# Second cross attention: value bias inside the product, value copy on ScalarE, router choice in fewer VectorE instructions

**Profile.** One profiled execution on the slowest core, in us unless ns is written; L12 is line 12 of the kernel. 1 busy time (PEld: TensorE's weight loads), 2 busy tenths in 40 slices (PEclk: granted clock), 3 DMA queues, 4 the chain that ended last, 5 costly groups with the idle time before them and its releaser, 6 DMA issues. The chain is left out here.

```text
span 1109.1 us, 23452 instructions
## 1 busy us (share of the span) xinstructions
PE 946.8 (85%) x7994; PEld 801.8 (72%) x7995; DVE 579.0 (52%) x1689; ACT 443.2 (40%) x1000; POOL 346.0 (31%) x368
## 2 busy tenths in 40 slices
PE   7999999977888869988839999997899597999990
PEld 5677777756787758877728999995777474888870
DVE  2555555655778867788630000002588551555555
ACT  2555445532777757777511111111333130333320
POOL 2122111001444445445830111110136560344440
PEclk9999999989899888989758999997999798999995
DMA  7098999105343352344129555504333121343428
GB/s 228 9 325 292 414 427 425 62 6 133 93 119 110 102 135 73 110 101 134 60 63 336 175 181 189 185 15 141 132 131 119 76 97 35 116 127 122 127 95 311
DMA packets 80241, 170.06 MB, mean 153 GB/s; under 512 B 10400, under 2 KB 55856, under 8 KB 74000
## 3 DMA queue, kind: packets, MB, share of 16 engines
q1 hardware_dynamic: 63616, 91.05, 26.6%
q0 software_dynamic: 13632, 73.37, 17.2%
q10 hardware_dynamic: 2896, 4.35, 1.2%
HBM read 83.85 MB, written 84.89 MB: 152 GB/s over the span
## 5 line engine op out<-in xcount | busy, mean ns | idle before, releaser
L1536 POOL DMA_INDIRECT ys<-r_all,to x85 | 81.7, 962 | 271.0 <-DVE r_all L1499 161.9
L1458 PE MATMUL bank<-w_all,r_all 128*128 x616 | 146.9, 380 | 0.0
L916 ACT ACTIVATE r_all<-bank,r_all 128x256 f32<-128x256 f32 x256 | 108.8, 482 | 64.4 <-DVE r_all L967 62.9
L1458 PEld LDWEIGHTS bank<-w_all,r_all 128*128 128x128 f32 x616 | 110.6, 190 | 12.0 <-issue 0.4
L1499 DVE COPY r_all<-bank 128x256 f32<-128x256 f32 x23 | 9.8, 425 | 163.9 <-PE bank L1458 163.9
L807 PE MATMUL bank<-ident,r_all 128*128 128x128 f32 x512 | 90.4, 305 | 4.3 <-issue 4.3
L1424 PE MATMUL bank<-r_all,w_all 128*128 128x128 f32 x736 | 88.9, 281 | 5.0 <-DMA w_all<-in_w 5.0
L967 DVE TENSOR_REDUCE r_all<-bank 128x2 f32<-128x512 f32 x128 | 86.3, 681 | 11.4 <-PE bank L797 10.8
L1424 PEld LDWEIGHTS bank<-r_all,w_all 128*128 128x128 f32 x736 | 87.0, 197 | 5.4 <-issue 5.4
L973 POOL TENSOR_TENSOR r_all<-r_all 128x512 f16<-128x512 f32 x64 | 76.0, 1189 | 40.8 <-ACT r_all L923 40.8
L923 ACT COPY r_all<-bank 128x512 f32<-128x512 f32 x128 | 76.0, 594 | 22.6 <-PE bank L807 21.8
(11 more groups left out here) (199 smaller groups left out, 1796.5 us busy)
## 6 DMA issues: line engine op xcount, KB each, us to landing
zs<-z_all POOLq DMA_DIRECT2D x15, 2304.0 KB, 21.6
w_all<-in_w SPq DMA_DIRECT2D x31, 1024.0 KB, 5.0
zs<-z_all POOLq DMA_DIRECT2D x8, 2112.0 KB, 17.3
r_all<-zs SPq DMA_DIRECT2D x62, 144.0 KB, 2.1
w_all<-in_ew SPq DMA_DIRECT2D x12, 640.0 KB, 5.3
w_all<-k_parts SPq DMA_DIRECT2D x16, 384.0 KB, 5.2
q_parts<-w_all SPq DMA_DIRECT2D x24, 128.0 KB, 2.4
k_parts<-w_all SPq DMA_DIRECT2D x8, 384.0 KB, 2.6
```

Of the source, the lines that this page charges most:

```text
L916: ins = act.activation(p[:, h % 2, q, :], s_ps[h % 2][:, q * S:(q + 1) * S], ACT.Exp, bias=nmax[:, h % 2, q:q + 1])
L1458: ins = pe.matmul(y_ps[p][:, 0:D], hT[:, p, i, :], w2[:, bass.ds(e * (MK * D) + i * D, D)], start=(i == 0), stop=(i == MK - 1))
L1536: pool.indirect_dma_start(ys, bass.IndirectOffsetOnAxis(m["to"][:, j:j + 1], 0), y[:, u, :], None).then_inc(y_out[u], 16)
```

**Timings so far.**

| What | us |
|---|---|
| median of 3 runs (1108.25 to 1108.8) | 1108.76 |
| the profiled execution, own time | 1110.85 |
| its span in the profile | 1109.1 |
| busy: PE, PEld, DVE, ACT, POOL | 946.8, 801.8, 579.0, 443.2, 346.0 |

**Reference program.**

```python
def _L1_xattn_ref(image_features, text_features, Wq, bq, Wk, bk, Wv, bv):
    query = einsum('bqi,ih->bqh', image_features, Wq) + bq
    key   = einsum('bkt,th->bkh', text_features, Wk) + bk
    value = einsum('bkt,th->bkh', text_features, Wv) + bv
    weights = softmax(einsum('bqh,bkh->bqk', query, key) * scale)
    return einsum('bqk,bkh->bqh', weights, value)

def _L1_ffn_ref(x, router_W, router_b, ...):          # E = 15 experts, K = 3
    probs = softmax(xt @ router_W + router_b)
    top_p, top_i = top_k(probs, K)
    cw[token, top_i] = top_p                          # gate weights, 0 elsewhere
    # shared expert + sum over experts of cw * expert(x)

x = x + _L0_xattn_ref(_layernorm(x), ctx, ...)
x = x + _L0_ffn_ref(_layernorm(x), ...)
x = x + _L1_xattn_ref(_layernorm(x), ctx, ...)        # the stage "cross1"
x = x + _L1_ffn_ref(_layernorm(x), ...)               # its router runs inside cross1
```

**Patch.** The value bias becomes row 97 of the value product: a row of ones under the context (written by one VectorE memset) meets a row that holds `bv1` under `wv`. The product then holds the biased values, and ScalarE copies them out of the bank behind its query activations, where VectorE added the bias and copied before. In the router the gate weights are the probabilities times the three-hot mask, in one instruction where two instructions (a product over three choices and a sum) stood; the choice number is likewise one `scalar_tensor_tensor` where two stood, and it doesn't wait for the gate weights.

```diff
--- before.py
+++ after.py
@@ -656,15 +656,12 @@
                                            r["atf"][:, 0:n, 0:1].to_broadcast([P, n, E]), ALU.is_equal))
         dve.nop().then_inc(r["oh_ready"], 1)
         return
-    oh, sel = (v[:, 0:n * top, :].rearrange("p (n k) e -> p n k e", k=top) for v in (r["oh"][r["picks"] % 2], r["sel"]))
+    oh = r["oh"][r["picks"] % 2][:, 0:n * top, :].rearrange("p (n k) e -> p n k e", k=top)
     own_step(dve, r, dve.tensor_tensor(oh, index, atf, ALU.is_equal))
     own_step(dve, r, dve.tensor_reduce(r["ohb"][:, t0:t1, :], oh.rearrange("p n k e -> p n e k"), AX, ALU.max))
     dve.nop().then_inc(r["oh_ready"], 1)
-    own_step(dve, r, dve.tensor_tensor(sel, oh, r["best"][:, 0:n, 0:top].unsqueeze(3).to_broadcast([P, n, top, E]), ALU.mult))
-    own_step(dve, r, dve.tensor_reduce(m["cw"][:, t0:t1, 0:E], sel.rearrange("p n k e -> p n e k"), AX, ALU.add))
-    own_step(dve, r, dve.tensor_tensor(sel, oh, r["jx"][:, 0:top].unsqueeze(1).unsqueeze(3).to_broadcast([P, n, top, E]),
-                                       ALU.mult))
-    own_step(dve, r, dve.tensor_reduce(r["dk"][:, 0:n, :], sel.rearrange("p n k e -> p n e k"), AX, ALU.add))
+    own_step(dve, r, dve.tensor_tensor(m["cw"][:, t0:t1, 0:E], r["val"][:, 0:n, :], r["ohb"][:, t0:t1, :], ALU.mult),
+             dve.scalar_tensor_tensor(r["dk"][:, 0:n, :], oh[:, :, 2, :], 2.0, oh[:, :, 1, :], ALU.mult, ALU.add))
     own_step(dve, r, dve.scalar_tensor_tensor(m["dest"][:, t0:t1, 0:E], r["dk"][:, 0:n, :], float(B * S),
                                               m["tokens"][:, t0:t1].unsqueeze(2).to_broadcast([P, n, E]), ALU.mult, ALU.add))
 
@@ -1643,9 +1640,12 @@
                 for dst, name in cross1_weights(m):
                     if name == "ctxT":
                         for f in range(2):
-                            act.dma_start(dst[:, f], a[name][f]).then_inc(m["c1_ctx_in"][f], 16)
+                            act.dma_start(dst[0:CP, f], a[name][f]).then_inc(m["c1_ctx_in"][f], 16)
+                    elif name == "wv1":
+                        act.dma_start(dst[0:CP], a[name]).then_inc(m["c1_w_in"], 16)
+                        act.dma_start(dst[CP:CP + 1, 0, :], a["bv1"].unsqueeze(0)).then_inc(m["c1_w_in"], 16)
                     else:
-                        src = a[name].partition_broadcast(P) if name in ("bv1", "rb") else a[name]
+                        src = a[name].partition_broadcast(P) if name == "rb" else a[name]
                         act.dma_start(dst, src).then_inc(m["c1_w_in"], 16)
             with act.Fori(0, TURNS) as i:
                 for u in range(V):
@@ -1682,9 +1682,9 @@
 
     cv = Carve(m["r"], m["RW"])
     cv.at = MOE_WORDS
-    return [(cv.take(P, KD, D), "wq1"), (cv.take(CP, KC, D), "wk1"), (cv.take(CP, KC, D), "wv1"),
-            (cv.take(P, KD, E1), "rw"), (cv.take(P, 2, KD), "bqk1"), (cv.take(P, D), "bv1"), (cv.take(P, E1), "rb"),
-            (cv.take(CP, 2, KC, S), "ctxT")]
+    return [(cv.take(P, KD, D), "wq1"), (cv.take(CP, KC, D), "wk1"), (cv.take(CP + 1, KC, D), "wv1"),
+            (cv.take(P, KD, E1), "rw"), (cv.take(P, 2, KD), "bqk1"), (cv.take(P, E1), "rb"),
+            (cv.take(CP + 1, 2, KC, S), "ctxT")]
 
 
 def ffn1_buffers(m):
@@ -1708,7 +1708,7 @@
     w = ffn1_buffers(m)
     sw1, sw2, sb1, x3T, cv = w["sw1"], w["sw2"], w["sb1"], w["x3T"], w["carve"]
     got = Carve(m["r"], m["RW"]).take(P, NT, D)
-    wq, wk, wv, rw, bqk, bv, rb, ctxT = (v for v, _ in cross1_weights(m))
+    wq, wk, wv, rw, bqk, rb, ctxT = (v for v, _ in cross1_weights(m))
     bqs, xn, xnT, n3 = cv.take(P, KD), cv.take(P, QT, D), cv.take(P, KD, S), cv.take(P, QT, D)
     qT, kT, v = cv.take(P, KD, S), cv.take(P, KD, S), cv.take(P, QT, D + 1)
     p, pT, x3_now = cv.take(P, QT, S), cv.take(P, QT, S), cv.take(P, KD, S)
@@ -1717,9 +1717,9 @@
     sem = m["sem"]
 
 
-    (kvq_job, att_job, ffn_job, kvq_act, att_act, ffn_act, kvq_dve, att_max, rec_ready, x3_ready, ffn_dve, xn_ready,
+    (kvq_job, att_job, ffn_job, kvq_act, att_act, ffn_act, v_ready, att_max, rec_ready, x3_ready, ffn_dve, xn_ready,
      n3_ready, z_kept, ones_set, w_in) = (sem("c1_" + s) for s in (
-         "kvq_job", "att_job", "ffn_job", "kvq_act", "att_act", "ffn_act", "kvq_dve", "att_max", "rec_ready", "x3_ready",
+         "kvq_job", "att_job", "ffn_job", "kvq_act", "att_act", "ffn_act", "v_ready", "att_max", "rec_ready", "x3_ready",
          "ffn_dve", "xn_ready", "n3_ready", "z_kept", "ones_set", "ffn_w_in"))
     ctx_in = m["c1_ctx_in"]
     row_in, x2_ready = [sem(f"c1_row_in{i}") for i in range(4)], sem("c1_x2_ready")
@@ -1754,7 +1754,7 @@
         if first:
             ge(pe, ctx_in[1 - par], 16 * ((f - (1 - par)) // 2) + 16 if isinstance(f, int) else 8 * (f - (1 - par)) + 16)
             ge(pe, kvq_act, 3 * f)
-            product(pe, kq_ps, S, lambda i, k: tile(wk[:, k], i), lambda i, k: cx[:, k, :], KC).then_inc(kvq_job, 1)
+            product(pe, kq_ps, S, lambda i, k: tile(wk[:, k], i), lambda i, k: cx[0:CP, k, :], KC).then_inc(kvq_job, 1)
         if third:
             ge(pe, n3_ready, t + 1)
             ge(pe, ffn_act, 2 * t)
@@ -1764,7 +1764,7 @@
             transposes(pe, pt_ps, p).then_inc(att_job, 1)
         if third:
             ge(pe, ffn_act, 2 * t + 1)
-            ge(pe, kvq_dve, b + 1 if second else b)
+            ge(pe, v_ready, b + 1 if second else b)
             if 0 <= b - 3 < EARLY:
                 pe_ranks(pe, r, m, b - 3, 2 * (b - 3), 2 * (b - 3) + 2, vl_ps[:, 32:64])
             product(pe, vl_ps, E1, lambda q, k: tile(x3_now[:, k], q),
@@ -1775,7 +1775,7 @@
             transposes(pe, xy_ps, xn).then_inc(kvq_job, 1)
         if second:
             ge(pe, att_act, 2 * b + 2)
-            ge(pe, kvq_dve, b + 1)
+            ge(pe, v_ready, b + 1)
             ge(pe, x3_ready, b)
             for q in range(QT):
                 for kt in range(QT):
@@ -1786,7 +1786,8 @@
             ge(pe, kvq_act, 3 * f + 2)
             product(pe, kq_ps, S, lambda i, k: tile(wq[:, k], i), lambda i, k: xnT[:, k, :], KD).then_inc(kvq_job, 1)
             ge(pe, ffn_dve, b)
-            product(pe, vl_ps, D, lambda q, k: tile(cx[:, k], q), lambda q, k: wv[:, k, :], KC).then_inc(kvq_job, 1)
+            product(pe, vl_ps, D, lambda q, k: tile(cx[0:CP + 1 - k, k], q), lambda q, k: wv[0:CP + 1 - k, k, :], KC)\
+                .then_inc(kvq_job, 1)
 
     def act_turn(act, b, par, first, second, third):
         f, t = b + 1, b - 1
@@ -1819,6 +1820,8 @@
                 ins = act.activation(qT[:, i, :], kq_ps[:, i * S:(i + 1) * S], ACT.Identity, bias=bqs[:, i:i + 1],
                                      scale=D ** -0.5)
             ins.then_inc(kvq_act, 1)
+            ge(act, kvq_job, 4 * f + 4)
+            act.copy(v[:, :, 0:D], vl_ps[:, :].rearrange("p (q d) -> p q d", q=QT)).then_inc(v_ready, 1)
 
     def dve_turn(dve, b, par, first, second, third):
         f, t = b + 1, b - 1
@@ -1865,10 +1868,6 @@
             ln_variance(dve, ln[1], b)
         if 0 <= b - 3 < EARLY:
             dve_slots(dve, r, m, 2 * (b - 3), 2 * (b - 3) + 2)
-        if first:
-            ge(dve, kvq_job, 4 * f + 4)
-            dve.tensor_tensor(v[:, :, 0:D], vl_ps[:, :].rearrange("p (q d) -> p q d", q=QT),
-                              bv.unsqueeze(1).to_broadcast([P, QT, D]), ALU.add).then_inc(kvq_dve, 1)
         if second:
             ge(dve, z_kept, b)
             ge(dve, ffn_job, 2 * b - 1)
@@ -1912,7 +1911,7 @@
             with sp.Fori(0, B // 2 - 1) as i:
                 for par in range(2):
                     sp.wait_ge(kvq_job, i * 8 + (4 * par + 4))
-                    sp.dma_start(ctxT[:, par], a["ctxT"][bass.ds(i * 2 + (par + 2), 1)].rearrange("o p k s -> (o p) k s"))\
+                    sp.dma_start(ctxT[0:CP, par], a["ctxT"][bass.ds(i * 2 + (par + 2), 1)].rearrange("o p k s -> (o p) k s"))\
                       .then_inc(ctx_in[par], 16)
                     words = E1 * KD * HID1
                     part = words // (B - 2)
@@ -1931,7 +1930,7 @@
         @block.tensor
         def _(pe):
             pe.wait_ge(m["c1_w_in"], 16 * 7)
-            pe.wait_ge(ones_set, 2)
+            pe.wait_ge(ones_set, 3)
             turns(pe, pe_turn)
 
         @block.scalar
@@ -1943,6 +1942,7 @@
         @block.vector
         def _(dve):
             dve.wait_ge(m["c1_w_in"], 16 * 7)
+            dve.memset(ctxT[CP:CP + 1, :, 0, :], 1.0).then_inc(ones_set, 1)
             turns(dve, dve_turn)
```

**Outcome.** The edit saved 0.78% of the run time.

The kernel after takes 1100.2 us (median of 4 runs, 1097.86 to 1102.33) against 1108.78 us before (4 runs, 1108.25 to 1109.63). The ratio is 0.9922 with a 95% interval of 0.9901 to 0.9942: 8.6 us less, where 3.7 us were forecast. The profiled executions lie further apart than the medians, with spans of 1096.1 and 1109.1 us; the profile of after is its fastest run, and that of before took 1110.85 us, 2 us above its median. So 13 us are seen in the profiles and 8.6 us in the medians, and the difference has to be placed with care.

The account below looks back on a forecast made before the run. TensorE's queue of 11.9 us per turn and VectorE's lateness bound the second cross attention. Four turns give 2.4 us, the last attention turn 0.8, spared lowered clock 0.5: 3.7 us less, 1105.0 us, range 1101.5 to 1108.0.

Parts of the forecast that it names:

- What binds: Second cross attention: TensorE's own queue takes 11.9 us per turn at full clock; VectorE falls behind once it also chooses experts.
- What VectorE is spared per turn: Second cross attention: 0.69 us for the value copy and 0.8 us for the choice, 1.5 us per turn.
- That ScalarE has room: Second cross attention: ScalarE, busy 4.6 us of 13, does the value copy while it would wait for the maximum.
- The last attention turn: End of the second cross attention: no product to hide behind, so the turn gives 0.8 us.
- After that nothing is gained: Routing block: the last choice waits for TensorE's ranks afterwards and gives nothing.
- the treatment of the lowered clock: Second cross attention: turns at a lowered clock give nearly nothing; smaller TensorE idle time may spare 0.5 us on average.
- VectorE's lateness: Four turns with choices and slots: only what VectorE is late can be gained, 0.6 us each, 2.4 us together.
- what a lowered turn costs: Second cross attention: if the clock is lowered in one or two more turns, each costs about 1.8 us more.

**Why the prediction was wrong.**

The kernel got 8.6 us faster (1108.78 to 1100.2 us) where 3.7 us were forecast. A turn below goes from the score product of one batch to that of the next. The main cause of the 8.6 us is that VectorE's list in a turn of the second cross attention got 1.5 us shorter, so that it is no longer late for the score product; TensorE then waits less, and its clock is no longer lowered to half. With unused VectorE work of the same length put back into the changed kernel it took 1107.84 us again, 0.9994 of the kernel before (0.9978 to 1.0010), and the turns of batches 3 to 6 took 54.77 us, as the 54.63 us before, where the changed kernel takes 48.27 us.

What binds, right. The prediction said that at full clock TensorE's own queue takes 11.9 us per turn, and that VectorE comes late only once it also picks experts. After the change the turns of batches 0 to 3 take 11.86 to 11.88 us, those of batches 4 to 6 12.08 to 12.18 us. The maximum of batch 4 came 1.28 us behind the end of its product before, and 0.08 us after.

What VectorE is spared per turn, right. Forecast were 0.69 us for the value copy and 0.8 us for the choice. The two new instructions take 190 and 183 ns, and from the first instruction that was replaced to the one behind them it is 0.32 us where it was 1.18.

That ScalarE has room, right: its copy takes 587 ns, it waits for the product, and it is over before the exponentials are asked for.

The last attention turn, forecast 0.8 us for the choice alone, gave 1.3 us in the profile up to the first product of the shared expert in the routing block (22.47 to 21.18 us). With only the router's part of the change it gave 0.8 us (21.65 us), and with only the value part 0.4 us (22.05 us), which the prediction had left out. After that nothing is gained, as forecast.

The step that failed is the treatment of the lowered clock. The prediction said that only what VectorE is late can be gained, that turns at full clock would give about 1.3 us each and turns at a lowered clock nearly nothing, and it put 0.5 us on average for a part of the lowered clock spared. Measured, the full-clock turns of batches 3 and 5 gave 0.55 and 0.11 us, and the turns of batches 4 and 6, which had the half clock, 2.77 and 2.93 us, more than the 1.28 and 1.35 us by which VectorE was late in them. It took the half clock as given, and VectorE's lateness as hidden behind it. The order is the other way round: the lateness comes first, and the half clock stands behind the waits that it makes. TensorE in the turn of batch 4 of the kernel before, with the late maximum on VectorE, in order of time:

```profile
821.64 1.89 PE L1741 MATMUL bank<-w_all 128*128 128x256 f32 x8
...
824.81 0.69 DVE L1827 TENSOR_REDUCE w_all<-bank 128x2 f32<-128x512 f32 x1
...
826.42 0.66 PE L1734 MATMUL bank<-ident,w_all 128*128 128x128 f32 x4 [0.72 <-ACT w_all L1797]
827.75 0.19 PE L710 MATMUL bank<-oh_bf,upper 128*128 128x30 bf16 x1 [0.67 <-ACT w_all L1808]
...
827.86 1.04 PE L1741 MATMUL bank<-r_all,w_all 128*128 128x15 f32 x8
829.31 1.12 PE L1734 MATMUL bank<-ident,w_all 128*128 128x128 f32 x4 [0.41 <-DVE w_all L137]
830.22 3.07 PE L1782 MATMUL bank<-w_all 128*128 128x257 f32 x8
```

The same part of the same turn in the kernel after:

```profile
817.39 0.69 DVE L1830 TENSOR_REDUCE w_all<-bank 128x2 f32<-128x512 f32 x1
...
818.87 1.04 PE L1734 MATMUL bank<-ident,w_all 128*128 128x128 f32 x8
820.45 0.19 PE L707 MATMUL bank<-oh_bf,upper 128*128 128x30 bf16 x1 [0.54 <-ACT w_all L1809]
...
820.56 1.04 PE L1741 MATMUL bank<-r_all,w_all 128*128 128x15 f32 x8
821.91 0.66 PE L1734 MATMUL bank<-ident,w_all 128*128 128x128 f32 x4 [0.30 <-DVE w_all L137]
822.40 1.90 PE L1782 MATMUL bank<-w_all 128*128 128x257 f32 x8
```

Before, three waits (0.72, 0.67 and 0.41 us) follow one another: two on ScalarE, which itself came late behind VectorE's maximum, and one on VectorE's layer norm. Then the transposes take 1.12 us in place of 0.66 and the attention product 3.07 us in place of 1.90. After, waits of 0.54 and 0.30 us are left. From the score product to the last transposes it is 7.67 us before (821.64 to 829.31) and 6.49 us after (815.42 to 821.91): 1.18 us that the turn loses by VectorE's lateness, at full clock. From there to the next score product it is 7.28 us before and 5.69 us after: 1.59 us by the half clock. The turn of batch 6 splits the same way, into 1.30 and 1.63 us. The prediction's own figure for what a lowered turn costs, 1.8 us, was nearly right; what it missed is that the change would take this cost away.

The split of the 6.4 us of the turns of batches 3 to 6 is then 3.1 us for VectorE's lateness (0.55, 1.18, 0.11 and 1.30 us) and 3.2 us for the half clock (1.59 and 1.63 us). The prediction had 2.4 us for the first and 0.5 us for the second. The first is near its sum by luck, since the turns that were to give it are not those that did. The two turns with the half clock, counted as nearly worthless, give 5.7 of the 6.4 us.

That the half clock in these turns needs the waits is shown from the other side too. With useless products in all three waits of TensorE, and VectorE as before, in the turns of batches 3 to 6, the half clock went away in these turns, and those of batches 4 and 6 fell from 14.95 and 15.07 us to 13.25 and 13.46 us although they hold 2.16 us more work. The half clock then came in the turn of batch 7, where no products had been put, and the kernel's time stayed the same (ratio 1.0003, 0.9991 to 1.0016). With one of the three waits filled it stayed in the turns of batches 4 and 6. On how the clock gate behaves under many short waits, the Trainium skill, in "TensorE: Matmul & The Clock Gate", section "A second HAM failure mode: psum-queue depth-cycling", describes a kernel whose TensorE idles briefly between groups of matmuls often enough that the clock goes back and forth between half and full. By that section the two turns would have been read as a loss that goes with the waits; the trace agrees, with waits of at most 0.79 us each ahead of the half clock in these two turns.

The waits alone don't tell when the clock falls. With only the router's part, the turn of batch 4 has waits of 0.67 and 0.42 us and full clock; with one wait filled in the kernel before, the same turn has waits of 0.67 and 0.42 us too, and the half clock. After the change TensorE waits 1.96 us for VectorE's layer norm in the turn of batch 0, and the transposes behind it run at full clock, 0.66 us:

```profile
774.11 0.66 PE L1734 MATMUL bank<-ident,w_all 128*128 128x128 f32 x4 [1.96 <-DVE w_all L137]
```

What else decides it, the runs don't show.

The parts of the change don't add up in the profiles. In the four turns the value part (the bias in the product and the copy on ScalarE) alone gave 0.8 us and left both stretches of half clock, the router part (the two instructions in place of four) alone gave 3.8 us and left one, both together gave 6.4 us and left none. In the times it was 2.3, 5.1 and 8.6 us, where the excess of 1.2 us lies within the intervals.

What stays open. The two profiles differ by 13.0 us, 4.4 us more than the medians. The turns of batches 3 to 6 and the last turn account for 7.7 us. Another 2.9 us lie in the turn of batch 0 (13.42 to 11.86 us) and in the start-up ahead of it (14.43 to 13.10 us), where the clock first has to rise and can fall once more. That second fall isn't tied to the change: the kernel before had it in two profiles, and it was there in the value part alone and in the changed kernel with VectorE's time put back, but it was missing in two kernels whose code is that of the kernel before up to the turn of batch 2 (those with filled waits), and in the router part alone. The start-up took 13.40 to 14.43 us in the five profiles of kernels that load the biases as before, and 13.10 to 13.99 us in the three others. Last, 2.7 us lie ahead of the second cross attention, where both kernels have the same instructions but for the load of one bias. They are mostly scatter: the five kernels with the old load reach the stage at 756.42 to 759.34 us, the three with the new one at 754.84, 755.84 and 758.85 us. How much of these 5.6 us belongs to the change in the median, the profiles can't tell.

**What to carry to other kernels.**

A lowered clock in a stage isn't a fixed price to be subtracted from the gain. Look for what TensorE waited for just ahead of it: if those waits come from the engine that the change relieves, the turns at the lowered clock are the ones that gain most, here 2.8 and 2.9 us each against 0.1 to 0.6 us for the turns at full clock. When one engine is late in a pipeline by a part of a turn, it pays to take off enough that it isn't late at all, since a change that takes only a part may leave the lowered clock where it is: with only the value copy taken from VectorE both stretches of half clock stayed. Look also at the stretch behind the one that was mended: with the waits of four turns filled by useless products the half clock came in the fifth. A second profile of the kernel before shows cheaply which stretches of half clock come back at the same place, and so can be worked on.

**What the runs showed of the hardware.**

Before the change half clock came in every second turn from that of batch 4 on (those of batches 4 and 6). A turn of TensorE that is 1.6 us longer by it lets VectorE catch up: in the turn after it (batch 5 before) the maximum starts at 838.59, 0.1 us behind the end of its product (838.48), and there is no lowering, though VectorE has the same work. Then it falls behind again. Where useless products kept the clock up, VectorE didn't catch up: its maximum came 1.14 to 1.35 us late for each of the batches 4 to 7.

A bias as a 97th row costs nothing in the product. The matmuls with 97 rows in the kernel after, 382 ns for one in the mean over the whole stage; from 780 to 850 us, where the clock is full, it is 379 ns with 97 rows and 379 ns with 96:

```profile
L1741 PE MATMUL bank<-r_all 97*128 97x256 f32 x32 | 9.6, 382 | 0.0
```

The memset that writes the row of ones, one partition of 512 elements, took 0.48 us, once, and the first key product waits for it: TensorE's wait ahead of that product was 4.45 us, where it was 4.00 us before.
